# The small layer's squares from the bank, and its two normalisations on VectorE

## The chip, the cores and the metric

The kernel runs on the 8 cores of one Trainium2 chip. Each core takes 4 of the 32 batches and computes them alone, with no exchange between cores. A core has a matrix engine (TensorE, PE in the profile; PEld is its weight load), VectorE (DVE), ScalarE (ACT), GpSimd (POOL), and SyncE (SP), which here issues the loads. The metric is the device time of one execution, in microseconds (us): that of the slowest core. Lower is better.

## The reference

Two layers, each a cross attention and a feed-forward part with residuals. The first attention is a linear one of small width ("the small layer" here with its feed-forward part, a routed low-rank product); the second is a full attention with 32 heads.

```
def _layernorm(x, axis=-1, eps=1e-05):
    m = jnp.mean(x, axis=axis, keepdims=True)
    v = jnp.var(x, axis=axis, keepdims=True)
    return (x - m) / jnp.sqrt(v + eps)
...
    out = jnp.einsum('bcn,oc->bon', out, Wo) + bo[None, :, None]          # _L0_xattn_ref
    norm = jnp.maximum(jnp.sqrt(jnp.sum(out * out, axis=1, keepdims=True)), 1e-12)
    return out / norm * g * np.sqrt(DIM)
...
    x = x + _L0_xattn_ref(_layernorm(x, axis=-1), ctx_4096, ctx_4096, ...)
    x = x + _L0_ffn_ref(_layernorm(x, axis=-1), ...)       # normalised y
    x = x + _L1_xattn_ref(_layernorm(x, axis=-1), ctx_4096, ctx_4096, ...)   # normalised z
    x = x + _L1_ffn_ref(_layernorm(x, axis=-1), ...)
```

The change touches the squares of `out` (whose sums make `norm`) and the two layer normalisations called y (ahead of the routed feed-forward part) and z (ahead of the second attention).

## The kernel before

Each core holds its 256 rows of x as two pairs p = 0, 1 (128 rows x 512 columns each, `xres`). The work is cut into named steps, and for each engine an order list written out by hand (`PE_ORDER`, `ACT_ORDER`, `POOL_ORDER`, `DVE_ORDER`) says in which order its steps run; `in_order` issues them so. A step begins with waits on semaphores that other steps raise, and an engine that waits does nothing else: the steps behind it in its list stay behind it.

The small layer of pair p is one chain of steps. PE's `output` (L476) writes the bank op, called `op0` in the code. ACT's `store_output` (L799) adds the bias and writes `obuf`, which raises `o_stored`; ACT's `square` (L805) squares `obuf` into `sq`; PE's `sum_squares` (L488) adds them over each batch; DVE's `bound_sum` (L1162), POOL's `inverse_norm` (L1007), ACT's `widen` (L812) and PE's `widen_norm` (L496) spread the inverse norm. DVE's `first_residual` (L1172 to L1178) scales `obuf`, adds it to x and takes mean and variance (`ymom`). POOL's `y_root` calls `inverse_root` (L221 to L224): add epsilon, power of -0.5, times the mean, times -1. ACT's `normalise_y` (L819) then applies scale and bias to x. PE transposes it (`transpose_y`, L504), and the feed-forward steps follow: `copy_y`, `router_and_low` (L513), `router_logits`, `scale_low`, `transpose_low`, `copy_low`, `ffn_output` (L525). DVE's `second_residual` (L1200 to L1204) adds the result and takes the statistics of z; POOL's `z_root`, ACT's `normalise_z` (L845), PE's `transpose_z` (L531), ACT's `z_high` (L851) and DVE's `z_low` (L1209) give the two parts of the latent rows with which the second layer's products (`queries`, `keys_values`) begin.

Between these steps the same engines work on the context's keys and values for the 8 groups of the second layer: ACT and DVE split the weights (`weights`, L792 and L1222), PE multiplies (`context_project`, L1379 to L1381 in `three_products`), ACT takes squares and the high part (`context_evacuate`, L872 and L876), POOL the root (`context_root`, L1025 and L1028), DVE the low part and the scaled keys (`context_values`, L1230; `context_scale`, L1240), PE transposes them (`context_keys`, L538) and ACT stores them (`context_keys`, L859). `context_project` of group 2 uses the bank op and waits for `o_stored` of pair 0. `context_keys` of PE waits for `context_scale`, and `context_project` of groups 6 and 7 for ACT's copy of groups 4 and 5.

Where the lists matter here, PE's reads

```
    widen_norm:1 transpose_z:0 context_keys:4 context_project:6 transpose_y:1 context_keys:5 router_and_low:1 queries:0
```

in one line (in the file it is broken differently), and earlier `context_project:2 sum_squares:0`, `context_project:4 context_keys:3`, and later `context_project:7 keys_values:0 context_keys:6 transpose_z:1 transpose_queries:0 transpose_keys:0 keys_values:1`.

SP issues the loads in its own order: the weights of the second layer's output are asked for once `ystats_ready` has come twice, those of the further groups when the buffers before them are used up.

Of the kernel before, what the change touches and what calls it, by code (L numbers as in the profile page):

```python
# [93 lines left out]
    exp_k:1.1.1 copy_q:0.3.0 copy_q:0.3.1 kq_high:0.1 kq_high:0.2 kq_high:0.3 exp_k:1.2.0 exp_k:1.2.1  # L94
    store_output:0 exp_q:1.1 exp_q:1.2 square:0 copy_k:1.1.0 exp_k:1.3.0 exp_k:1.3.1 copy_k:1.1.1
    context_evacuate:2 weights:3 copy_q:1.0.0 copy_q:1.0.1 widen:0 context_keys:2 weights:4 copy_k:1.2.0
    copy_k:1.2.1 exp_q:1.3 context_evacuate:3 copy_q:1.1.0 copy_q:1.1.1 weights:5 normalise_y:0 context_keys:3
    copy_k:1.3.0 copy_k:1.3.1 copy_y:0 copy_g:1 copy_q:1.2.0 router_exp:0 copy_q:1.2.1 copy_q:1.3.0 copy_q:1.3.1
    copy_low:0 context_evacuate:4 weights:6 store_output:1 square:1 widen:1 context_evacuate:5 normalise_z:0
    context_keys:4 z_high:0 normalise_y:1 weights:7 copy_y:1 router_exp:1 context_evacuate:6 context_keys:5  # L100
    copy_low:1 kq_high:1.0 kq_high:1.1 square_queries:0 kq_high:1.2 context_evacuate:7 wo_high:0.0 evacuate:0
    normalise_z:1 kq_high:1.3 z_high:1 copy_queries:0 wo_high:0.1 wo_high:0.2 copy_keys:0 wo_high:0.3 evacuate:1
    context_keys:6 square_queries:1 evacuate:2 kq_high:2.0 kq_high:2.1 exp_scores:0 square_queries:2 context_keys:7
    copy_queries:1 copy_keys:1 copy_keys:2 kq_high:2.2 probs_high:0 evacuate:3 exp_scores:1 square_queries:3
    kq_high:2.3 attended_high:0 copy_queries:2 probs_high:1 wo_high:1.0 wo_high:1.1 wo_high:1.2 kq_high:3.0
    exp_scores:2 evacuate:4 square_queries:4 kq_high:3.1 wo_high:1.3 copy_queries:3 copy_keys:3 attended_high:1
    evacuate:5 kq_high:3.2 kq_high:3.3 exp_scores:3 probs_high:2 square_queries:5 copy_queries:4 copy_keys:4
    kq_high:4.0 wo_high:2.0 wo_high:2.1 wo_high:2.2 attended_high:2 evacuate:6 probs_high:3 copy_keys:5 wo_high:2.3
    kq_high:4.1 square_queries:6 evacuate:7 exp_scores:4 copy_queries:5 attended_high:3 kq_high:4.2 kq_high:4.3
    copy_keys:6 square_queries:7 copy_queries:6 probs_high:4 exp_scores:5 evacuate:8 kq_high:5.0 kq_high:5.1  # L110
    wo_high:3.0 wo_high:3.1 wo_high:3.2 wo_high:3.3 attended_high:4 kq_high:5.2 probs_high:5 copy_keys:7
    kq_high:5.3 square_queries:8 exp_scores:6 evacuate:9 copy_queries:7 attended_high:5 copy_keys:8
    square_queries:9 copy_queries:8 exp_scores:7 probs_high:6 evacuate:10 kq_high:6.0 kq_high:6.1 wo_high:4.0
    wo_high:4.1 wo_high:4.2 exp_scores:8 square_queries:10 copy_keys:9 kq_high:6.2 copy_queries:9 attended_high:6
    evacuate:11 probs_high:7 kq_high:6.3 copy_keys:10 square_queries:11 copy_queries:10 exp_scores:9 probs_high:8
    evacuate:12 attended_high:7 wo_high:4.3 copy_keys:11 square_queries:12 copy_queries:11 exp_scores:10
# [94 lines left out]
def semaphores(nc, stack, names):  # L211
# [1155 lines left out]
def pair_of(t, p):  # L1367

    return t[:, p, :]
# [217 lines left out]
```

## Time and profile before

| | us |
|---|---|
| median of 3 runs | 280.81 (279.47 to 280.86) |
| the profiled execution | 278.12 |
| its span on the slowest core (core 7) | 275.9 |
| spans of the 8 cores | 274.4 to 275.9 |
| busy of core 7: PE, DVE, ACT, POOL | 256.1, 182.9, 187.7, 153.2 |
| mean granted clock of PE, all cores | 0.993 to 0.994 |

The page has the busy time of each engine, the span in 40 slices of 6.9 us (digits are tenths), the chain of work that ended last, and groups of instructions by line. Busy time of PE is a time in which products stream or wait closely behind each other; a stop is shown in the timeline by a bracket, [idle before <-what ended it]. A granted clock of 1.00 is 2.4 GHz, of 0.50 it is 1.2 GHz.

### The profile page before, as it was taken

The page shows a single profiled execution, that of the slowest core. Times are in us where ns is not written, and L with a number is a line of the kernel's source. Part 1 is how long each engine was busy: PE and PEld are TensorE (multiplying, and loading weights), DVE is VectorE, ACT ScalarE, POOL GpSimd, SP SyncE. Part 2 cuts the span into 40 slices and gives each one's busy share as a digit, 9 for nine tenths or more (in the row PEclk, how much of TensorE's full clock was granted, in tenths as well). Part 3 has the DMA queues.
Part 4 walks back from the last instruction along what each step waited for, and adds up shares of the span by engine and source line. Part 5 has one row for each costly group of instructions (what it writes and reads, how often), then busy time and mean ns, then how long its engine had stood idle before and what let it go on. Part 6 is the DMA issues. An engine that isn't in the chain of part 4 may idle for free.

```text
span 275.9 us, 5107 instructions; the slowest of 8 cores (274.4 to 275.9 us)
## 1 busy us (share of the span) xinstructions
PE 256.1 (93%) x1716; PEld 211.1 (77%) x1716; DVE 182.9 (66%) x333; ACT 187.7 (68%) x503; POOL 153.2 (56%) x180
## 2 busy tenths in 40 slices
PE   5699999999986996988999999999999999999795
PEld 5366766599845875877888898888988898888573
DVE  0699999879247446456767754854865586776854
ACT  2276999998654578389788679758755958566500
POOL 1106541665808059688899588847863773423631
PEclk9999999999999998999999999999999999999999
DMA  4999600000000830563455433281207222482002
GB/s 130 274 295 327 234 2 1 2 0 2 2 0 2 245 138 0 151 229 118 138 151 208 151 117 114 71 245 68 80 1 207 101 76 76 102 280 77 5 0 76
DMA packets 9530, 31.03 MB, mean 112 GB/s; under 512 B 1568, under 2 KB 1824, under 8 KB 9504
## 3 DMA queue, kind: packets, MB, share of 16 engines
q1 hardware_dynamic: 9216, 30.17, 35.0%
q10 hardware_dynamic: 288, 0.52, 0.8%
q8 instruction: 14, 0.23, 0.3%
q14 instruction: 12, 0.10, 0.1%
HBM read 30.17 MB, written 0.52 MB: 111 GB/s over the span
## 4 chain that ended last, share of the span: by engine, by line
PE 83%; DVE 4%; POOL 4%; ACT 3%; DMA 3%; issue 2%; SPq 0%; ACTq 0%; POOLq 0%
PE op L1379 5%; PE op L1380 5%; PE op L1381 5%; PE tqp L1379 5%; PE tqp L1381 5%; PE tqp L1380 5%; PE kp L636 5%; PE kp L407 3%; PE qp L1379 3%; PE gmp L442 3%; PE qp L1381 3%; PE qp L1380 3%; PE op L476 3%; PE gmp L1379 3%; PE op L566 3%; PE qp L396 3%
## 5 line engine op out<-in xcount | busy, mean ns | idle before, releaser
L1034 POOL TENSOR_TENSOR l_wkq<-raw_kq,l_wkq 128x768 fp32r<-128x768 f32 x32 | 59.2, 1866 | 15.6 <-ACT l_wkq L887 15.6
L887 ACT ACTIVATE l_wkq<-raw_kq 128x768 fp32r<-128x768 f32 x32 | 26.2, 845 | 2.3 <-DMA raw_kq<-in_l_w 2.0
L1059 POOL TENSOR_TENSOR p_norm<-p_exp,prec 128x512 f32<-128x512 f32 x16 | 17.8, 1113 | 17.6 <-DVE prec L1293 16.5
L1379 PE MATMUL op<-l_wkq,latent_t 128*128 128x512 f32 x64 | 26.5, 414 | 0.9 <-issue 0.9
L1379 PE MATMUL tqp<-l_wo,oT 128*128 128x512 f32 x64 | 25.9, 405 | 1.1 <-issue 0.9
L1380 PE MATMUL op<-l_wkq,latent_t 128*128 128x512 f32 x64 | 25.4, 397 | 0.0
L1381 PE MATMUL op<-l_wkq,latent_t 128*128 128x512 f32 x64 | 25.2, 394 | 0.0
L1381 PE MATMUL tqp<-l_wo,oT 128*128 128x512 f32 x64 | 25.2, 393 | 0.0
L1380 PE MATMUL tqp<-l_wo,oT 128*128 128x512 f32 x64 | 25.1, 392 | 0.0
L1000 POOL TENSOR_TENSOR qn<-qn,qrec 128x1024 f32<-128x1024 f32 x8 | 16.8, 2106 | 13.2 <-DVE qrec L1140 13.2
L942 ACT ACTIVATE p_exp<-kp,bias 128x128 f32<-128x128 f32 x64 | 22.7, 375 | 0.2
L1271 DVE TENSOR_REDUCE q_ss<-q_sq 128x4 f32<-128x512 f32 x16 | 10.9, 684 | 15.0 <-ACT q_sq L915 14.9
L1379 PE MATMUL gmp<-l_wkq,latent_t 128*128 128x256 f32 x64 | 19.2, 301 | 0.5 <-DVE ks L1265 0.4
L1381 PE MATMUL gmp<-l_wkq,latent_t 128*128 128x256 f32 x64 | 18.4, 288 | 0.0
L1380 PE MATMUL gmp<-l_wkq,latent_t 128*128 128x256 f32 x64 | 18.4, 288 | 0.0
L915 ACT ACTIVATE q_sq<-op 128x512 f32<-128x512 f32 x16 | 9.6, 601 | 12.1 <-PE op L1381 12.1
L1041 POOL TENSOR_TENSOR q_r<-q_ms,consts 128x4 f32<-128x4 f32 x16 | 17.0, 1065 | 1.3
L957 ACT ACTIVATE oT<-qp 128x512 fp32r<-128x512 f32 x16 | 9.6, 598 | 10.9 <-PE qp L1381 9.2
L770 ACT ACTIVATE kexp<-kp,knmax 128x512 f32<-128x512 f32 x16 | 10.9, 696 | 8.0 <-DVE knmax L1121 8.0
L1306 DVE TENSOR_TENSOR oT<-qp,oT 128x512 fp32r<-128x512 f32 x16 | 11.0, 688 | 7.6 <-ACT oT L957 7.5
L1313 DVE TENSOR_TENSOR xres<-tqp,xres 128x512 f32<-128x512 f32 x16 | 11.0, 686 | 6.1 <-PE tqp L1381 6.0
L1379 PEld LDWEIGHTS tqp<-l_wo,oT 128*128 128x128 f32 x64 | 12.0, 188 | 3.9 <-issue 1.2
(257 smaller groups left out, 793.9 us busy)
## 6 DMA issues: line engine op xcount, KB each, us to landing
raw_kq<-in_l_w SPq DMA_DIRECT2D x16, 768.0 KB, 6.8
raw_kv<-in_l_w SPq DMA_DIRECT2D x8, 512.0 KB, 12.9
obuf<-in_l_w SPq DMA_DIRECT2D x8, 512.0 KB, 4.1
raw_wo<-in_l_w SPq DMA_DIRECT2D x8, 512.0 KB, 4.8
raw_kq<-in_f_wq SPq DMA_DIRECT2D x3, 256.0 KB, 5.9
raw_kq<-in_f_sc SPq DMA_DIRECT2D x3, 256.0 KB, 7.7
xres<-in_x SPq DMA_DIRECT2D x2, 256.0 KB, 6.2
cn<-in_ctx SPq DMA_DIRECT2D x2, 256.0 KB, 7.7
```

Of the source, the lines that this page charges most:

```text
L636: mm = nc.tensor.matmul(sp_[:, at:at + P], qT[:, b, half * P:(half + 1) * P], keys(i, b), start=True, stop=True)
L887: nc.scalar.activation(kq(group, 0, q * KQ_PIECE, KQ_PIECE), raw_piece(raw_kq, q, KQ_PIECE), ACT.Copy).then_inc(S["kq_high"], 1)
L942: last = nc.scalar.activation(pe_[:, a, :], sp_[:, a * P:(a + 1) * P], ACT.Exp, bias=bias[:, a:a + 1], accum_out=psum_[:, a:a + 1])
L1000: nc.gpsimd.tensor_tensor(heads(qn[:, :, j, :]), heads(qn[:, :, j, :]), spread(qrec[:, p, :, j, :], L0_DH), ALU.mult).then_inc(S["q_norm"], 1)
L1034: nc.gpsimd.tensor_tensor(kq(group, 1, q * KQ_PIECE, KQ_PIECE), raw_piece(raw_kq, q, KQ_PIECE), plain(kq(group, 0, q * KQ_PIECE, KQ_PIECE) ...
L1041: return nc.gpsimd.tensor_tensor(root[:], mean[:], consts[:, 0:n], ALU.pow)
L1059: nc.gpsimd.tensor_tensor(pn[:], pe_[:], spread(prec[:], P), ALU.mult).then_inc(S["p_normed"], 1)
L1306: nc.vector.tensor_tensor(by_batch(oT[:, 1, :, :]), by_head(op), plain(by_batch(oT[:, 0, :, :])), ALU.subtract).then_inc(S["o_split"], 1)
L1313: nc.vector.tensor_tensor(at, yp, at, ALU.add).then_inc(S["y_added"], 1)
L1379: nc.tensor.matmul(out, stationary[0], moving[0], start=first, stop=False)
L1380: nc.tensor.matmul(out, stationary[0], moving[1], start=False, stop=False)
L1381: return nc.tensor.matmul(out, stationary[1], moving[0], start=False, stop=last)
```

## The change

The squares are taken by ACT directly from the bank op, with the bias, and the step comes ahead of the store. The store keeps its work but stands later: for pair 0 behind the two exponentials `exp_q:1.1` and `exp_q:1.2`, for pair 1 directly behind the square. `normalise_y` and `normalise_z` leave ACT; they become one DVE instruction each, which subtracts the mean and multiplies by the inverse deviation. They stand directly behind `first_residual` and `second_residual` of their pair. `y_root` and `z_root` stop behind the power, so POOL does two operations for each in place of four; `u_root`, at the kernel's end, still does four. PE's and POOL's lists stay as they are.

```
 ACT_ORDER
-    exp_k:1.1.1 copy_q:0.3.0 copy_q:0.3.1 kq_high:0.1 kq_high:0.2 kq_high:0.3 exp_k:1.2.0 exp_k:1.2.1
-    store_output:0 exp_q:1.1 exp_q:1.2 square:0 copy_k:1.1.0 exp_k:1.3.0 exp_k:1.3.1 copy_k:1.1.1
+    exp_k:1.1.1 copy_q:0.3.0 copy_q:0.3.1 kq_high:0.1 kq_high:0.2 kq_high:0.3 exp_k:1.2.0 exp_k:1.2.1 square:0
+    exp_q:1.1 exp_q:1.2 store_output:0 copy_k:1.1.0 exp_k:1.3.0 exp_k:1.3.1 copy_k:1.1.1 context_evacuate:2
...
-    copy_low:0 context_evacuate:4 weights:6 store_output:1 square:1 widen:1 context_evacuate:5 normalise_z:0
-    context_keys:4 z_high:0 normalise_y:1 weights:7 copy_y:1 router_exp:1 context_evacuate:6 context_keys:5
+    weights:6 square:1 store_output:1 widen:1 context_evacuate:5 context_keys:4 z_high:0 weights:7 copy_y:1
+    router_exp:1 context_evacuate:6 context_keys:5 copy_low:1 kq_high:1.0 kq_high:1.1 square_queries:0 kq_high:1.2
...
 DVE_ORDER
-    first_residual:0 context_values:3 context_scale:3 reciprocal_k:1 sum_q:1.3 reciprocal_q:1.3 router_logits:0
-    scale_low:0 scale_mix:1 weights:5 context_values:4 weights:6 bound_sum:1 second_residual:0 first_residual:1
-    context_scale:4 context_values:5 context_scale:5 z_low:0 weights:7 router_logits:1 scale_low:1
-    second_residual:1 context_values:6 sum_queries:0 context_values:7 context_scale:6 values_low:0 wo_low:0.0
+    first_residual:0 normalise_y:0 context_values:3 context_scale:3 reciprocal_k:1 sum_q:1.3 reciprocal_q:1.3
+    router_logits:0 scale_low:0 scale_mix:1 weights:5 context_values:4 weights:6 bound_sum:1 second_residual:0
+    normalise_z:0 first_residual:1 normalise_y:1 context_scale:4 context_values:5 context_scale:5 z_low:0 weights:7
+    router_logits:1 scale_low:1 second_residual:1 normalise_z:1 context_values:6 sum_queries:0 context_values:7
...
+def inverse_deviation(nc, chain, mom, r, consts):
+
+    chain.link(nc.gpsimd.tensor_tensor(r[:, 0:1], mom[:, 1:2], consts[:, LN_COL:LN_COL + 1], ALU.add))
+    return nc.gpsimd.tensor_tensor(r[:, 1:2], r[:, 0:1], consts[:, 0:1], ALU.pow)
+
 def inverse_root(nc, chain, mom, r, consts):
-    chain.link(nc.gpsimd.tensor_tensor(r[:, 0:1], mom[:, 1:2], consts[:, LN_COL:LN_COL + 1], ALU.add))
-    chain.link(nc.gpsimd.tensor_tensor(r[:, 1:2], r[:, 0:1], consts[:, 0:1], ALU.pow))
+    chain.link(inverse_deviation(nc, chain, mom, r, consts))
...
             def store_output(p):
+                act.wait_ge(S["sq_done"], p + 1)
+                nc.scalar.activation(pair_of(obuf, p), op0, ACT.Identity, bias=bo[:]).then_inc(S["o_stored"], 1)
+
+            def square(p):
                 if p == 0:
                     act.wait_ge(S["f_in"], 80)
                 act.wait_ge(S["o_done"], p + 1)
-                nc.scalar.activation(pair_of(obuf, p), op0, ACT.Identity, bias=bo[:]).then_inc(S["o_stored"], 1)
-            def square(p):
-                act.wait_ge(S["o_stored"], p + 1)
                 at_least(act, S["ss_done"], p)
-                nc.scalar.activation(sq[:], pair_of(obuf, p), ACT.Square).then_inc(S["sq_done"], 1)
+                nc.scalar.activation(sq[:], op0, ACT.Square, bias=bo[:]).then_inc(S["sq_done"], 1)
...
-                inverse_root(nc, chain, ymom, yr, consts).then_inc(S["yr_ready"], 1)
+                inverse_deviation(nc, chain, ymom, yr, consts).then_inc(S["yr_ready"], 1)
...
-                inverse_root(nc, chain, zmom, zr, consts).then_inc(S["zr_ready"], 1)
+                inverse_deviation(nc, chain, zmom, zr, consts).then_inc(S["zr_ready"], 1)
...
+                dve.wait_ge(S["o_stored"], p + 1)
                 dve.wait_ge(S["rp_done"], p + 1)
...
+            def normalise_y(p):
+                dve.wait_ge(S["yr_ready"], p + 1)
+                at_least(dve, S["zt_done"], p)
+                nc.vector.tensor_scalar(yn[:], pair_of(xres, p), ymom[:, 0:1], yr[:, 1:2], ALU.subtract,
+                                        ALU.mult).then_inc(S["yn_ready"], 1)
+
+            def normalise_z(p):
+                dve.wait_ge(S["zr_ready"], p + 1)
+                dve.wait_ge(S["yt_done"], p + 1)
+                nc.vector.tensor_scalar(zn[:], pair_of(xres, p), zmom[:, 0:1], zr[:, 1:2], ALU.subtract,
+                                        ALU.mult).then_inc(S["zn_ready"], 1)
```

## Rows read from the trace of the kernel before

**Rows 1.** The page of core 7: engines, slices (share of the DMA engines), the chain.

```profile
PE 256.1 (93%) x1716; PEld 211.1 (77%) x1716; DVE 182.9 (66%) x333; ACT 187.7 (68%) x503; POOL 153.2 (56%) x180
...
DMA  4999600000000830563455433281207222482002
...
PE 83%; DVE 4%; POOL 4%; ACT 3%; DMA 3%; issue 2%; SPq 0%; ACTq 0%; POOLq 0%
```

**Rows 2.** Timeline of PE, core 7: start us, length us, engine line op out<-in, [idle before].

```profile
53.63 0.36 PE L1379 MATMUL op<-kv_high,kv_low 128*128 128x256 f32 x1
...
68.37 0.38 PE L538 MATMUL op<-ident,context_ks 128*128 128x128 f32 x2
...
76.34 3.65 PE L476 MATMUL op<-qT,mT 128*64 128x512 f32 x16 [0.67 <-ACT qT L740]
...
81.43 1.05 PE L488 MATMUL tqp<-same_batch,sq 128*128 128x2 f32 x8 [0.38 <-ACT sq L805]
...
87.63 0.66 PE L531 MATMUL kp<-ident,normalised 128*128 128x128 f32 x4 [1.78 <-ACT normalised L845]
88.72 0.44 PE L538 MATMUL qp<-ident,context_ks 128*128 128x128 f32 x2 [0.43 <-DVE context_ks L1240]
89.72 0.38 PE L1379 MATMUL qp<-kv_high,kv_low 128*128 128x256 f32 x1 [0.56 <-ACT kT_last L859]
...
92.68 0.60 PE L504 MATMUL tqp<-ident,normalised 128*128 128x128 f32 x4
```

**Rows 3.** Timeline of ACT, core 7, around the stores, squares and one normalisation.

```profile
51.03 0.69 ACT L799 ACTIVATE obuf<-op,l_bo 128x512 f32<-128x512 f32 x1 [0.36 <-PE op L476]
...
53.52 0.62 ACT L805 ACTIVATE sq<-obuf 128x512 f32<-128x512 f32 x1
...
80.03 0.69 ACT L799 ACTIVATE obuf<-op,l_bo 128x512 f32<-128x512 f32 x1 [1.41 <-PE op L476]
80.75 0.63 ACT L805 ACTIVATE sq<-obuf 128x512 f32<-128x512 f32 x1
...
86.78 0.80 ACT L845 ACTIVATE normalised<-xres,zr 128x512 f32<-128x512 f32 x1
```

**Rows 4.** Timeline of DVE, core 7, at the kernel's start: the first normalisation.

```profile
7.69 0.18 DVE L1091 BATCH_NORM_AGGREGATE moments<-stats 128x2 f32<-128x6 f32 x1
...
8.81 0.55 DVE L1096 TENSOR_SCALAR xn<-xres,moments,rstd 128x512 f32<-128x512 f32 x1 [0.95 <-POOL rstd L994]
```

**Rows 5.** Timeline of DVE, core 7, behind the residuals.

```profile
66.23 0.18 DVE L1178 BATCH_NORM_AGGREGATE ymom<-ystats 128x2 f32<-128x6 f32 x1
...
67.39 0.42 DVE L1240 TENSOR_TENSOR context_ks<-op,context_r 128x256 f32<-128x256 f32 x1
...
88.14 0.18 DVE L1178 BATCH_NORM_AGGREGATE ymom<-ystats 128x2 f32<-128x6 f32 x1
...
88.24 0.43 DVE L1240 TENSOR_TENSOR context_ks<-qp,context_r 128x256 f32<-128x256 f32 x1
...
103.88 0.86 DVE L1230 TENSOR_TENSOR v_last<-qp,v_last 64x256 fp32r<-64x256 f32 x2 [1.16 <-ACT v_last L876]
```

**Rows 6.** Timeline of POOL, core 7: one of the operations that go.

```profile
85.28 0.19 POOL L223 TENSOR_TENSOR zr<-zmom,zr 128x1 f32<-128x1 f32 x1
```

**Rows 7.** The page's groups: busy us, mean ns of one, idle before.

```profile
L915 ACT ACTIVATE q_sq<-op 128x512 f32<-128x512 f32 x16 | 9.6, 601 | 12.1 <-PE op L1381 12.1
...
L1313 DVE TENSOR_TENSOR xres<-tqp,xres 128x512 f32<-128x512 f32 x16 | 11.0, 686 | 6.1 <-PE tqp L1381 6.0
```

**Rows 8.** Windows, core 0, then core 7; the clock stands behind POOL's count.

```profile
89.00:92.50 3.50, 3.49 (x16) 3.49 (x17) 2.27 (x3) 2.09 (x3) 0.05 (x1) 0.52 0.89 220
...
108.00:111.50 3.50, 3.39 (x15) 3.27 (x15) 0.41 (x2) 2.87 (x8) 2.79 (x3) 0.54 0.21 46
```

**Rows 9.** Timeline of PE, core 0: first product of context_project:6, and the next step.

```profile
89.01 0.52 PE L1379 MATMUL qp<-kv_high,kv_low 128*128 128x256 f32 x1 [0.56 <-ACT kT_last L859]
...
93.48 0.60 PE L504 MATMUL tqp<-ident,normalised 128*128 128x128 f32 x4
```

More of the change, by code:

```diff
@@ L103 @@
[L103 to L112, printed above, removed]
@@ L123 @@
-    exp_scores:15 attended_high:14 probs_high:15 f1_high:0 f1_high:1 f1_high:2 f1_high:3 attended_high:15 u_high:0
-    u_high:1
+    exp_k:1.1.1 copy_q:0.3.0 copy_q:0.3.1 kq_high:0.1 kq_high:0.2 kq_high:0.3 exp_k:1.2.0 exp_k:1.2.1 square:0
+    exp_q:1.1 exp_q:1.2 store_output:0 copy_k:1.1.0 exp_k:1.3.0 exp_k:1.3.1 copy_k:1.1.1 context_evacuate:2
+    weights:3 copy_q:1.0.0 copy_q:1.0.1 widen:0 context_keys:2 weights:4 copy_k:1.2.0 copy_k:1.2.1 exp_q:1.3
+    context_evacuate:3 copy_q:1.1.0 copy_q:1.1.1 weights:5 context_keys:3 copy_k:1.3.0 copy_k:1.3.1 copy_y:0
@@ new lines @@
+    copy_g:1 copy_q:1.2.0 router_exp:0 copy_q:1.2.1 copy_q:1.3.0 copy_q:1.3.1 copy_low:0 context_evacuate:4
+    weights:6 square:1 store_output:1 widen:1 context_evacuate:5 context_keys:4 z_high:0 weights:7 copy_y:1
+    router_exp:1 context_evacuate:6 context_keys:5 copy_low:1 kq_high:1.0 kq_high:1.1 square_queries:0 kq_high:1.2
+    context_evacuate:7 wo_high:0.0 evacuate:0 kq_high:1.3 z_high:1 copy_queries:0 wo_high:0.1 wo_high:0.2
+    copy_keys:0 wo_high:0.3 evacuate:1 context_keys:6 square_queries:1 evacuate:2 kq_high:2.0 kq_high:2.1
@@ L813, in widen @@
                                      ACT.Copy).then_inc(S["rwide_ready"], 1)
-            def normalise_y(p):
-                act.wait_ge(S["yr_ready"], p + 1)
-                at_least(act, S["zt_done"], p)
-                nc.scalar.activation(yn[:], pair_of(xres, p), ACT.Identity, bias=yr[:, 2:3],
-                                     scale=yr[:, 1:2]).then_inc(S["yn_ready"], 1)
             def copy_y(p):
@@ L839, in copy_low @@
                                      scale=FFN_HEADS * FFN_SCALING).then_inc(S["lt_copied"], 1)
-            def normalise_z(p):
-                act.wait_ge(S["zr_ready"], p + 1)
-                act.wait_ge(S["yt_done"], p + 1)
-                nc.scalar.activation(zn[:], pair_of(xres, p), ACT.Identity, bias=zr[:, 2:3],
-                                     scale=zr[:, 1:2]).then_inc(S["zn_ready"], 1)
             def z_high(p):
@@ L975, in _ @@
                 "store_output": store_output,
-                "square": square, "widen": widen, "normalise_y": normalise_y, "copy_y": copy_y, "router_exp": router_exp,
-                "copy_low": copy_low, "normalise_z": normalise_z, "z_high": z_high,
+                "square": square, "widen": widen, "copy_y": copy_y, "router_exp": router_exp,
+                "copy_low": copy_low, "z_high": z_high,
                 "context_evacuate": context_evacuate, "context_keys": context_keys,
@@ L1355, in _ @@
                 "reciprocal_k": reciprocal_k, "scale_mix": scale_mix, "bound_sum": bound_sum,
-                "first_residual": first_residual, "router_logits": router_logits, "scale_low": scale_low,
+                "first_residual": first_residual, "normalise_y": normalise_y, "normalise_z": normalise_z,
+                "router_logits": router_logits, "scale_low": scale_low,
                 "second_residual": second_residual, "z_low": z_low, "context_low": context_low, "weights": weights,
```

91 lines of the change are left out of this document (49 added, 42 removed).

## The prediction

> **What bounds the kernel now.** I read the page first: TensorE (PE) is busy for 93% of the span, the chain that ended last is 83% PE, and the DMA engines move nothing from about 35 to 90 us, so no load is being waited for there [rows 1]. Then I went through the timeline of each engine between 44 and 115 us, where the small layer runs; core 7, the slowest, is meant unless another is named. PE has almost no idle time from 53.6 us to 76 us, and then several short stops, each with its releaser: 0.67, 0.38, 1.78, 0.43 and 0.56 us between 76 and 90 us [rows 2]. From about 115 us on PE hardly ever waits. So an edit pays or costs only by what it does to those stops, and by any new stop that it makes in the stretch where PE has none. Everything lost or won before 115 us goes straight to the end.
>
> **What the edit does to the queues.** Every engine takes its steps strictly in the order lists, so the question for each moved step is who stands behind it. Four things change: the squares come before the store on ScalarE (ACT); four normalisations leave ACT; the same four enter VectorE's (DVE) list, each directly behind the step that makes its statistics; and GpSimd (POOL) does two small operations for each instead of four.
>
> **A, the store behind the exponentials.** Before, store_output:0 ran at 51.03 us, two exp_q followed, and square:0 ran at 53.52 us [rows 3]. The two swap places. The store frees the bank op for context_project:2, whose first product began at 53.63 us, straight behind PE's transposes [rows 2]. Now the store starts at 53.52 and takes 0.69 us [rows 3], ends at 54.21, and PE starts about 0.06 us behind an ACT end (square ended at 81.38, PE went on at 81.43 [rows 2, 3]): 54.27. That is 54.27 - 53.63 = **+0.64 us**. The earlier square wins nothing here, because sum_squares:0 stands behind context_project:2 on PE. The new square, from the bank and with a bias, is not in the trace: a plain square from a bank takes 0.60 us [rows 7], an Identity with two per-partition operands 0.80 [rows 3]; I take the store's 0.69, the nearest form. A lies between 0.55 and 0.75.
>
> **The price of one normalisation on DVE.** The trace has this very sequence at the kernel's start: statistics at 7.69 (0.18 us), two POOL operations, then the subtract-and-scale of 128x512 at 8.81, 0.55 us long [rows 4]. From the end of the statistics to the end of the scale: 8.81 + 0.55 - 7.87 = 1.49 us, of which 0.94 is DVE standing still, with all that is queued behind it. If the next instruction overlaps the tail by 0.1 us it is 1.39. The two POOL operations saved (0.19 us each [rows 6]) shorten a path on which POOL's answer had not been last; from now on it is.
> The Trainium skill (VectorE: DVE Perf Modes, The perf-mode tier table) holds that fp32 tensor_scalar between SBUF operands runs at twice the rate of tensor_tensor. The row here shows 0.55 us against 0.69 for a tensor_tensor of the same 512 columns [rows 4, 7], less than that. By the rule's half, 0.34 us, the price would be 1.28 and the three terms below together some 0.5 us smaller.
>
> **B, context_scale:3.** In the new list normalise_y:0 stands between first_residual:0 and context_values:3, context_scale:3. Statistics were at 66.23 and context_scale:3 ended at 67.81 [rows 5]; PE's context_keys:3, which needs it, began at 68.37 [rows 2]. With A and the price, context_scale:3 ends at 67.81 + 0.64 + 1.49 = 69.94, PE starts at 69.99, and PE alone would have been there at 68.37 + 0.64 = 69.01: **+0.98 us** (0.85 to 1.1). The normalised y itself is early, but nobody was waiting for it. ACT, rid of its normalisation, only waits longer for the same PE step.
>
> **C, the stretch from 80 to 93 us.** Here the change has its gain. square:1 takes the store's slot at 80.03, sq is ready 0.7 us sooner, and PE's stop of 0.38 us before sum_squares:1 goes [rows 2, 3]: **-0.38**. Also normalise_z:0 runs on DVE right when z_root:0 answers, about 84.9 to 85.4, instead of on ACT from 86.78 to 87.58 behind context_evacuate:5 [rows 3], so PE's stop of 1.78 us before transpose_z:0 goes too. But what is late next is context_keys:4, the step behind it on PE: it waits for context_scale:4, which stood directly behind first_residual:1 (88.14, then 88.24 [rows 5]) and now has normalise_y:1 ahead of it. Its end moves from 88.67 to 88.67 - 0.38 + 1.49 = 89.78, PE's step from 88.72 to 89.83, and context_project:6 with it: **net +1.11 us** (0.95 to 1.15). The 1.78 us are not won; they become part of one long stop of about 3.7 us.
>
> **D, the last normalisation.** normalise_z:1 enters DVE's list ahead of context_values:6 and costs 1.49 us there, a little more if POOL is still in kq_low:1.0. DVE had 1.16 us of idle time before context_values:7 at 103.88 [rows 5], which covers most; the rest, 0.33, pushes the unbroken DVE work up to z_low:1, on which keys_values:1 waits. ACT, 0.8 us less loaded there, gives z_high:1 some tenths back, but z_low:1 is held by DVE's order. **+0.3 us** (0 to 0.6).
>
> **E, the clock.** In the before trace each of the 8 cores has exactly one short stretch at a granted clock of 0.5 (1.2 GHz), and full clock (2.4 GHz) around it: cores 0, 1, 2, 3 and 5 around 89 to 92 us, behind PE's stops between 85 and 89 us; cores 4, 6 and 7 around 108 to 111, behind the stops between 104 and 108 (one core of each kind stands in [rows 8]). Core 0 needed 93.48 - 89.01 = 4.47 us for context_project:6, core 7 at full clock 92.68 - 89.72 = 2.96 [rows 2, 9]: a stretch costs 1.5 us where it falls on products. The change takes products away from the first place: the stretch between the last product of context_project:5 and the first of context_project:6 grows from 4.3 (85.4 to 89.72) to about 5.8 us. The second place stays as it is. So a core may now meet both. Bounds: -0.5 us (each core again once, and more of it on a stop) to +1.5 us (a core pays twice in full; the slowest core makes the time). I take **+0.5**, the middle, since one core of eight suffices, but part of the first slow stretch will now lie on PE's stop.
>
> **Sum.** 0.64 + 0.98 + 1.11 + 0.3 + 0.5 = 3.5 us. The profiled execution took 278.12 us, 275.9 of them span; it would become 281.6. The median of the three runs is 280.81, 2.7 us above the profiled one; the edit adds to either alike: 280.81 + 3.5 = **284.3 us**, 1.2% slower. What runs behind 115 us is unchanged, and loads come no later for it: the output weights are asked for when y's second statistics are ready, which in C comes 0.38 us sooner relative to PE.
>
> **The rivals.**
> 1. *Two slow stretches in full.* If the slowest core meets a low clock at both places and both fall on products, E is 1.5: 280.81 + 3.0 + 1.5 = 285.3. For it: the first stop is longer than the one that already caught five cores, and the second is as long as the one that caught the other three. Against it: none of eight cores met both before. The Trainium skill (TensorE: Matmul & The Clock Gate, HAM oscillation — how this bites in real kernels) says that a wait long enough brings the clock down again at every recurrence, not once; by that this rival is the likelier, the trace so far shows one per core.
> 2. *Not slower: the delays are swallowed.* One mechanism: the later stops of PE (0.67 us at 76.34 and those after) are set by something that keeps its own time, a load or a queue not fed by PE, so that a PE later by A + B + C just waits less there. It decides once the stops behind the delays sum to more than them; they do (0.67 + 0.38 + 1.78 + 0.43 + 0.56 = 3.8 us [rows 2]). Then the time stays at 280.8. Against it: each stop's releaser is an ACT or DVE row that itself follows a PE row, and no DMA runs there [rows 1, 2].
> 3. *One slow stretch per core, and cheap normalisations.* E is 0 or below and the price is 1.28: 280.81 + 0.64 + 0.8 + 0.9 + 0.1 = 283.2, with E at -0.5 282.7.
> That the edit doesn't do what it says is hardly open: same shapes, same sources, and half of POOL's operations is what the new helper issues.
>
> **How the numbers follow.** Forecast 0.5, rival 1 0.2, rival 3 0.2, rival 2 0.1. The range reaches from below rival 3 to above rival 1: 282.3 to 285.7; rival 2 lies outside it. About 0.5% (1.4 us) is what a measurement of this kernel can tell from no change. Slower by more takes the forecast, rival 1 and nearly all of rival 3: 0.87; within it 0.10 (rival 2, and the low end of rival 3); faster 0.03, since even with B, C's loss and D gone only 0.38 us is won.
>
> **What would show it.** A: PE idle before context_project:2, released by ACT's store, about 0.4 to 0.65 us. B: PE idle before context_keys:3 near 70 us. C: no stop before sum_squares:1 and transpose_z, and 3 to 4 us before context_keys:4, released by DVE. E: the granted clock of each core around 91 and 110 us. Wrong would be: no new stop between 54 and 76 us, or normalise rows on DVE that start without the 0.9 us of standing still ahead of them.

## The result, and the profile after

The changed kernel takes 285.08 us in the median against 280.77 for the kernel before, run beside it on the same chip: a ratio of 1.0171, with an interval of 1.0124 to 1.0218. The medians differ by 4.3 us where 3.5 were forecast; by the ratio it is 4.8, and its interval reaches from 3.5 to 6.1. Two of its five executions, 302.85 and 319.76 us, had cores of one die at a mean granted clock of 0.80 to 0.89 and are left out of the ratio. The profiled execution took 283.81 us with a span of 281.7 (core 6); core 7, which the rows of before come from, has 281.4.

The page of core 6, engines, answers to [rows 1]. DVE has four instructions more, ACT four less, POOL eight less, and PE is busy for 2 us more with the same 1716 matmuls.

```profile
PE 258.0 (92%) x1716; PEld 212.9 (76%) x1716; DVE 186.6 (66%) x337; ACT 185.5 (66%) x499; POOL 151.7 (54%) x172
```

The timeline of PE on core 7 after the change, the steps of [rows 2] and the two transposes behind them:

```profile
53.17 0.38 PE L1386 MATMUL op<-kv_high,kv_low 128*128 128x256 f32 x1 [0.37 <-ACT obuf L802]
...
70.50 0.44 PE L543 MATMUL op<-ident,context_ks 128*128 128x128 f32 x2 [2.42 <-DVE context_ks L1246]
...
80.14 3.65 PE L481 MATMUL op<-qT,mT 128*64 128x512 f32 x16 [0.67 <-ACT qT L745]
...
84.69 0.95 PE L493 MATMUL tqp<-same_batch,sq 128*128 128x2 f32 x8
...
88.99 0.66 PE L536 MATMUL kp<-ident,normalised 128*128 128x128 f32 x4
...
93.45 0.69 PE L543 MATMUL qp<-ident,context_ks 128*128 128x128 f32 x2 [3.81 <-DVE context_ks L1246]
94.71 0.58 PE L1386 MATMUL qp<-kv_high,kv_low 128*128 128x256 f32 x1 [0.57 <-ACT kT_last L850]
...
99.48 0.60 PE L509 MATMUL tqp<-ident,normalised 128*128 128x128 f32 x4
...
112.28 0.44 PE L543 MATMUL qp<-ident,context_ks 128*128 128x128 f32 x2 [1.66 <-DVE context_ks L1246]
...
114.32 0.63 PE L627 MATMUL kp<-ident,qs 128*128 128x128 f32 x4 [1.17 <-DVE qs L1284]
```

Two stops are new, both where the forecast put them: 0.37 us before context_project:2 (released by ACT's store) and 2.42 us before context_keys:3 (released by DVE). The stops of 0.38 us before sum_squares:1 and 1.78 us before transpose_z:0 are gone, and the stop before context_keys:4 has grown from 0.43 to 3.81 us. All eight cores show 2.41 or 2.42 us at the second place and 3.77 to 3.81 at the third.

The timeline of DVE on core 7: the four normalisations and the context scalings behind them.

```profile
66.93 2.12 DVE L1176 TENSOR_SCALAR normalised<-xres,ymom,yr 128x512 f32<-128x512 f32 x1 [0.95 <-POOL yr L222]
...
70.02 0.42 DVE L1246 TENSOR_TENSOR context_ks<-op,context_r 128x256 f32<-128x256 f32 x1
...
88.39 0.55 DVE L1183 TENSOR_SCALAR normalised<-xres,zmom,zr 128x512 f32<-128x512 f32 x1 [1.00 <-POOL zr L222]
...
92.52 0.55 DVE L1176 TENSOR_SCALAR normalised<-xres,ymom,yr 128x512 f32<-128x512 f32 x1 [0.94 <-POOL yr L222]
92.98 0.42 DVE L1246 TENSOR_TENSOR context_ks<-qp,context_r 128x256 f32<-128x256 f32 x1
...
108.98 0.55 DVE L1183 TENSOR_SCALAR normalised<-xres,zmom,zr 128x512 f32<-128x512 f32 x1 [0.94 <-POOL zr L222]
```

Three of the four cost what [rows 4] gave: 0.94 to 1.00 us of standing still, then 0.55. The first one takes 2.12 us, on every core. What POOL does meanwhile, timeline of core 7:

```profile
66.34 0.56 POOL L222 TENSOR_TENSOR yr<-yr,consts 128x1 f32<-128x1 f32 x1
66.86 1.90 POOL L991 TENSOR_TENSOR qn<-qn,qrec 128x1024 f32<-128x1024 f32 x1
```

POOL answers the root of y and in the same breath starts normalise_q:1.2, a multiply of 128x1024 that ends at 68.76. DVE's normalisation was issued at 66.93 and ends at 69.05, some 0.3 us behind it.

The clock, in the windows of core 7 (granted clock behind POOL's count):

```profile
71.50:75.00 3.50, 3.50 (x29) 3.17 (x29) 0.40 (x2) 1.71 (x3) 2.99 (x2) 0.51 0.00 0
91.50:98.50 7.00, 4.48 (x19) 4.08 (x20) 4.15 (x8) 1.91 (x3) 0.75 (x2) 0.53 0.82 290
108.00:111.50 3.50, 2.62 (x23) 2.42 (x21) 2.47 (x7) 2.21 (x10) 3.02 (x8) 1.00 0.00 0
```

Before, core 7 had its one stretch at 1.2 GHz at 108 to 112 us [rows 8]. Now it has one behind the new stop at 70 us and one that is twice as long, from within the stop before 93 us on, and none at 108. All eight cores are low somewhere between 91 and 99 us, five of them for some 7 us; five are low at 71 to 75; none at 108.

Start times of the same instructions in the two profiled executions, us, and how far each is shifted:

| step | core 7 before | after | shift | core 0 before | after | shift |
|---|---|---|---|---|---|---|
| ACT, first step behind output:0 | 51.03 | 49.96 | -1.07 | 50.32 | 51.44 | +1.12 |
| context_project:2 | 53.63 | 53.17 | -0.46 | 52.92 | 54.65 | +1.73 |
| context_keys:3 | 68.37 | 70.50 | +2.13 | 67.65 | 71.98 | +4.33 |
| output:1 | 76.34 | 80.14 | +3.80 | 75.62 | 80.00 | +4.38 |
| context_keys:4 | 88.72 | 93.45 | +4.73 | 88.01 | 93.31 | +5.30 |
| transpose_y:1 | 92.68 | 99.48 | +6.80 | 93.48 | 98.68 | +5.20 |
| transposes of qs (L627) | 107.28 | 114.32 | +7.04 | 108.08 | 113.53 | +5.45 |
| end of span | 275.9 | 281.4 | +5.5 | 275.1 | 280.5 | +5.4 |

The first line is how far each core was before anything of the change could act. From there the steps of the shift are, on core 7: 0.61, 2.59, 1.67, 0.93, 2.07, 0.24, -1.54, together 6.57; on core 0: 0.61, 2.60, 0.05, 0.92, -0.10, 0.25, -0.05, together 4.28. The two agree to 0.01 us on four of them, which are the edit: 0.61 + 2.59 + 0.93 + 0.24 = 4.37. They differ on the other three, which lie where core 7 is at the low clock in one execution or the other. Core 0 has one stretch of 3.5 us in both, so its 4.28 us are the edit's without the clock.

### The profile page after: what moved, and what is told of

It reads as the page before. It is cut to its first block, busy times and chain, and to the rows that moved or that the text cites. A ratio compares the mean times of both kernels' runs of the same rounds, so it can differ in the third digit from the quotient of the medians.

```text
span 281.7 us, 5100 instructions; the slowest of 8 cores (279.7 to 281.7 us)
## 1 busy us (share of the span) xinstructions
PE 258.0 (92%) x1716; PEld 212.9 (76%) x1716; DVE 186.6 (66%) x337; ACT 185.5 (66%) x499; POOL 151.7 (54%) x172
## 4 chain that ended last, share of the span: by engine, by line
PE 55%; DVE 4%; POOL 4%; issue 2%; ACT 1%; POOLq 0%; ACTq 0%
PE tqp L1386 5%; PE tqp L1388 5%; PE tqp L1387 5%; PE op L1386 5%; PE op L1387 5%; PE op L1388 5%; PE kp L641 5%; PE gmp L1386 2%; PE gmp L1387 2%; PE gmp L1388 2%; PE kp L627 2%; PE qp L653 2%; PE qp L1386 2%; POOL l_wkq L1025 2%; PE qp L1387 2%
## 5 line engine op out<-in xcount | busy, mean ns | idle before, releaser
L1386 PE MATMUL gmp<-l_wkq,latent_t 128*128 128x256 f32 x64 | 18.7, 293 | 0.4 <-DVE ks L1271 0.4
L1387 PE MATMUL gmp<-l_wkq,latent_t 128*128 128x256 f32 x64 | 17.9, 279 | 0.0
L1388 PE MATMUL gmp<-l_wkq,latent_t 128*128 128x256 f32 x64 | 17.9, 279 | 0.0
L941 ACT ACTIVATE pT<-qp 128x512 fp32r<-128x512 f32 x16 | 9.6, 599 | 7.8 <-PE qp L653 4.5
```

The source lines that it names most:

```text
L1386: nc.tensor.matmul(out, stationary[0], moving[0], start=first, stop=False)
L1387: nc.tensor.matmul(out, stationary[0], moving[1], start=False, stop=False)
L1388: return nc.tensor.matmul(out, stationary[1], moving[0], start=False, stop=last)
```

## The experiments

Theory: the loss is three delays on PE by order (A the late store, B and C the two y normalisations ahead of a context scaling), B being large because the normalisation on DVE waits for an operation of POOL. Rival: the delays matter little by themselves and the low clock that they bring about makes the loss, so that mending one only moves it. Ratios are to the kernel before, on the same chip.

**store_next** takes A away.

```diff
 ACT_ORDER of the changed kernel
-    square:0 exp_q:1.1 exp_q:1.2 store_output:0
+    square:0 store_output:0 exp_q:1.1 exp_q:1.2
```

> The changed kernel, with store_output:0 moved up to stand directly behind square:0, ahead of the two exponentials (term A undone). Theory: context_project:2 finds its bank free, PE's stop of 0.36 us before it (0.64 us from start to start) goes, and PE reaches the later steps 0.6 us sooner; the kernel takes about 0.6 us less than the changed one, 1.015 of the time before, the rest of the loss stays. Rival (the stop costs nothing, as later stops take it up): the stop goes and the time stays at 1.017, with the stop before context_keys:3 longer by 0.6 us.

Measured: 284.28 us, ratio 1.0152 (1.0101 to 1.0203). PE has no stop before context_project:2; the others stand, as the timeline of PE on core 0 shows:

```profile
70.04 0.44 PE L542 MATMUL op<-ident,context_ks 128*128 128x128 f32 x2 [2.42 <-DVE context_ks L1245]
...
91.37 0.69 PE L542 MATMUL qp<-ident,context_ks 128*128 128x128 f32 x2 [3.80 <-DVE context_ks L1245]
```

The place of A is shown. Its size is not: 0.6 us is less than the two intervals can tell apart.

**pool_early** takes POOL's long operation out of the way of the first normalisation.

```diff
 POOL_ORDER of the changed kernel
-    normalise_q:1.1 context_root:3 y_root:0 normalise_q:1.2
+    normalise_q:1.1 normalise_q:1.2 context_root:3 y_root:0
```

> The changed kernel, with one step moved on GpSimd: normalise_q:1.2 stands ahead of context_root:3 and y_root:0 instead of behind them, so that no long GpSimd operation runs while VectorE does normalise_y:0. Theory (VectorE's subtract-and-scale from SBUF to SBUF stands still while a GpSimd operation of 128x1024 runs, and ends only behind it): the normalise_y:0 row shrinks from 2.12 to about 0.55 us, PE's stop before context_keys:3 from 2.42 to about 0.9 us, and the low clock behind that stop (71 to 75 us, on five of the cores) goes; the kernel takes about 1.5 to 2.5 us less than the changed one, 1.008 to 1.012 of the time before. Rival (the instruction is slow by itself there, with its two operands just made, or waits for something else): the row stays at 2.1 us and the time at 1.017.

Measured: 284.7 us, ratio 1.0144 (1.0067 to 1.0221). Timeline of POOL on core 0:

```profile
60.17 5.53 POOL L991 TENSOR_TENSOR qn<-qn,qrec 128x1024 f32<-128x1024 f32 x2
```

of DVE on core 0:

```profile
64.94 1.30 DVE L1166 TENSOR_TENSOR xres<-xres,obuf 128x512 f32<-128x512 f32 x1
...
68.14 0.55 DVE L1176 TENSOR_SCALAR normalised<-xres,ymom,yr 128x512 f32<-128x512 f32 x1 [0.94 <-POOL yr L222]
```

and of PE on core 0:

```profile
70.14 0.44 PE L543 MATMUL op<-ident,context_ks 128*128 128x128 f32 x2 [1.45 <-DVE context_ks L1246]
```

The normalisation is back at 0.55 us, so it was POOL's operation that held it. PE's stop falls by 0.97 us and not by 1.57: the operation now runs beside the residual's add, which takes 1.30 us instead of 0.69 and ends at 66.24, 0.54 us behind POOL's 65.70. So part of the wait has moved to an earlier operation. The time does not decide: the expected 1.008 to 1.012 lies within the interval, and so does the change's own 1.0171. No core is low at 71 to 75 us any more, but six of eight are low for some 7 us between 88 and 99, and core 7 for as long a second time at 111 to 119: it ends at 282.1 us, the other seven at 278.1 to 280.4 (cores 0 and 5, with two short stretches, at 280.0 and 280.4). For the slowest core of this run the rival fits.

**y_behind** takes B and C away together.

```diff
 DVE_ORDER of the changed kernel
-    normalise_y:0 context_values:3 context_scale:3
+    context_values:3 context_scale:3 normalise_y:0
...
-    normalise_y:1 context_scale:4 context_values:5 context_scale:5
+    context_scale:4 context_values:5 context_scale:5 normalise_y:1
```

> The changed kernel, with normalise_y:0 behind context_scale:3 and normalise_y:1 behind context_scale:5 on VectorE; everything else as changed. Theory (the loss is what stands behind the normalisations in VectorE's list): the stops before context_keys:3 (2.42 us) and context_keys:4 (3.8 us) shrink to under 0.3 and to about 2.2 us; y for pair 0 comes late by some tenths, as normalise_y:0 still ends behind GpSimd's normalise_q:1.2 (its row about 1.5 to 2 us). Of the loss A and about 0.3 us stay, and C turns to -0.4: about 1.002 to 1.006 of the time before. Rival (VectorE's added work itself costs, wherever it stands): at least 1.010.

Measured: 281.02 us, ratio 1.0032 (1.0000 to 1.0063). No stop before context_keys:3. Timeline of PE on core 1:

```profile
88.32 0.44 PE L541 MATMUL qp<-ident,context_ks 128*128 128x128 f32 x2 [2.30 <-DVE context_ks L1244]
```

and of DVE on core 1:

```profile
67.77 1.77 DVE L1174 TENSOR_SCALAR normalised<-xres,ymom,yr 128x512 f32<-128x512 f32 x1
```

The first normalisation still waits for POOL (1.77 us), but nobody waits behind it. So of the change's 1.7% all but 0.3% hangs on where two instructions stand in DVE's list. In this run cores 1, 2 and 4, with one low stretch of 3.5 us, end at 275.5 to 276.0 us, and cores 0, 6 and 7, with two of 7 us, at 279.0 to 279.6: the clock makes a difference of 3.0 to 4.1 us between single cores.

**first_y_behind** moves the first of the two alone.

```diff
 DVE_ORDER of the changed kernel
-    normalise_y:0 context_values:3 context_scale:3
+    context_values:3 context_scale:3 normalise_y:0
```

> The changed kernel with only the first y normalisation moved, behind context scaling 3 on DVE. Theory: the stop before context_keys:3 is gone and the one before context_keys:4 stays 3.8 us; of the 4.1 us that moving both gave, 2.4 to 2.9 us: 282.2 us, ratio 1.005 to 1.010. Rival (with the first stop mended, PE only comes to the second one earlier and waits longer there): the stop before context_keys:4 grows to 5 us or more, ratio 1.012 or more.

Measured: 286.5 us against 283.55 on this chip, ratio 1.0095 (1.0052 to 1.0139). The stop before context_keys:3 is gone, that before context_keys:4 stays 3.77 to 3.80 us. With the ratios of the change and of y_behind, B is worth about 0.8% and C about 0.6%; the intervals are about as wide as these values, so the sizes are better read from the table of shifts.

**split_q** cuts POOL's operation in two, to ask how DVE is held up.

```diff
 normalise_q of the changed kernel
-                nc.gpsimd.tensor_tensor(heads(qn[:, :, j, :]), heads(qn[:, :, j, :]),
-                                        spread(qrec[:, p, :, j, :], L0_DH), ALU.mult).then_inc(S["q_norm"], 1)
+                parts = [slice(b, b + 1) for b in range(2)] if (p, j) == (1, 2) else [slice(0, 2)]
+                for b in parts:
+                    last = nc.gpsimd.tensor_tensor(heads(qn[:, b, j, :]), heads(qn[:, b, j, :]),
+                                                   spread(qrec[:, p, b, j, :], L0_DH), ALU.mult)
+                last.then_inc(S["q_norm"], 1)
```

> The changed kernel with the one operation on POOL that runs beside the first y normalisation (the third normalisation of queries, 128x1024) cut into two of 128x512 at the same place. What is asked is how that normalisation on DVE is held up: 2.12 us instead of 0.55. Theory (DVE waits until POOL's operation has ended, the whole of it, and goes in between two): it takes 1.2 to 1.5 us, as POOL's first half ends some 0.95 us after its start, and POOL's second half starts late or takes about 1.5 us, as it waits in its turn; the stop before context_keys:3 falls by about the same, to 1.5 to 1.8 us. Rival (the two share the memory's ports and both go on at a lower rate as long as POOL works): 2.0 to 2.2 us as before, whatever the cut.

Timeline of DVE on core 0:

```profile
69.97 1.26 DVE L1179 TENSOR_SCALAR normalised<-xres,ymom,yr 128x512 f32<-128x512 f32 x1 [0.96 <-POOL yr L222]
```

and of POOL on core 0:

```profile
69.91 2.23 POOL L993 TENSOR_TENSOR qn<-qn,qrec 128x512 f32<-128x512 f32 x2
```

The normalisation takes 1.26 us (on all eight cores) and PE's stop falls to 1.56. POOL's two halves take 1.05 and 1.22 us, 2.23 from start to end, where the whole took 1.90. So DVE waits for the end of one operation and goes in between; that the second half waits in its turn fits its 1.22 us. The rival, a shared rate, would have left 2.0 to 2.2. The Trainium skill (SBUF — State Buffer, SBUF: two separate sides) states this: the port pair that DVE and GpSimd share is an exclusive lock for a whole instruction, whoever starts first. The trace agrees, with 2.12, 1.26 and 0.55 us for the same instruction behind a whole, a half and no operation of POOL.

**two_inputs** writes the y normalisations in another form.

```diff
 normalise_y of the changed kernel
-                nc.vector.tensor_scalar(yn[:], pair_of(xres, p), ymom[:, 0:1], yr[:, 1:2], ALU.subtract,
-                                        ALU.mult).then_inc(S["yn_ready"], 1)
+                nc.vector.scalar_tensor_tensor(yn[:], pair_of(xres, p), ymom[:, 0:1],
+                                               yr[:, 1:2].to_broadcast([P, pair_of(xres, p).shape[-1]]),
+                                               ALU.subtract, ALU.mult).then_inc(S["yn_ready"], 1)
```

> The changed kernel with the y normalisations written as a scalar-tensor-tensor operation, the inverse deviation as a second tensor spread along the row, in place of the form with two scalars. Theory (what waits is any DVE operation with a second stream from SBUF while POOL reads): the first still ends behind POOL's operation, 2.1 to 2.4 us, and the undisturbed one takes 0.69 to 0.75 instead of 0.55. Rival (only the form with two scalars, which runs at a higher rate, is held up): the first takes 0.7 to 1.3 us and the stop before context_keys:3 falls to 1.1 to 1.7 us.

Timeline of DVE on core 0:

```profile
69.21 2.38 DVE L1176 SCALAR_TENSOR_TENSOR normalised<-xres,ymom,yr 128x512 f32<-128x512 f32 x1 [0.96 <-POOL yr L222]
...
93.42 0.75 DVE L1176 SCALAR_TENSOR_TENSOR normalised<-xres,ymom,yr 128x512 f32<-128x512 f32 x1 [0.94 <-POOL yr L222]
```

It waits as well, and costs 0.2 us more undisturbed. The form is no way out; the place in POOL's list or in DVE's is. Split_q ran once, at 286.91 us, and two_inputs twice, at 290.65 and 291.62, where the kernel before takes 283.55 on this chip; without an interval, only their rows are read.

**squares_alone** puts only the squares' part into the kernel before, and **norms_alone** is the changed kernel without it.

```diff
 squares_alone, the kernel before (waits that move along left out); norms_alone undoes the same lines in the changed one
-                act.wait_ge(S["o_stored"], p + 1)
-                nc.scalar.activation(sq[:], pair_of(obuf, p), ACT.Square).then_inc(S["sq_done"], 1)
+                act.wait_ge(S["o_done"], p + 1)
+                nc.scalar.activation(sq[:], op0, ACT.Square, bias=bo[:]).then_inc(S["sq_done"], 1)
 ACT_ORDER
-    store_output:0 exp_q:1.1 exp_q:1.2 square:0 ... store_output:1 square:1
+    square:0 exp_q:1.1 exp_q:1.2 store_output:0 ... square:1 store_output:1
```

> The kernel before, with the squares' part alone: taken from the bank with the bias, ahead of the store, in the places of the changed order; the normalisations stay on ScalarE with four GpSimd operations. Theory: PE's stop before context_project:2 costs 0.64 us, the stop of 0.38 us before sum_squares:1 goes, all else as before: +0.26 us, 1.000 to 1.002 of the time before, so that this part of the change is near nothing. Rival (the squares from the bank slow PE or ScalarE by themselves, or A is swallowed): 1.005 or more, or below 0.999.

> The changed kernel with the squares and stores as in the kernel before: only the normalisations are on DVE. Theory: no stop before context_project:2 beyond 0.37 us, the stop before context_keys:3 stays 2.4 us, and before context_keys:4 PE stops 3.4 to 3.8 us with about 0.4 more before sum_squares; 284.5 us, ratio 1.010 to 1.020. The squares part alone gave 1.0005, so nearly all of the change's cost should be here. Rival (the two parts cost only together, through the clock): 282 us or less.

Measured: squares_alone 279.98 us, ratio 1.0005 (0.9969 to 1.0041); norms_alone 286.86 us, ratio 1.0214 (1.0155 to 1.0274). Timeline of PE, squares_alone, core 1:

```profile
53.59 0.39 PE L1379 MATMUL op<-kv_high,kv_low 128*128 128x256 f32 x1 [0.36 <-ACT obuf L796]
...
86.95 0.66 PE L530 MATMUL kp<-ident,normalised 128*128 128x128 f32 x4 [1.78 <-ACT normalised L844]
```

and norms_alone, core 0:

```profile
71.07 0.44 PE L542 MATMUL op<-ident,context_ks 128*128 128x128 f32 x2 [2.42 <-DVE context_ks L1245]
...
84.18 1.05 PE L492 MATMUL tqp<-same_batch,sq 128*128 128x2 f32 x8 [0.38 <-ACT sq L809]
...
93.01 0.44 PE L542 MATMUL qp<-ident,context_ks 128*128 128x128 f32 x2 [3.76 <-DVE context_ks L1245]
```

The squares' part stands still for 0.36 us in one place (0.6 from start to start, A) and is rid of 0.38 in another, and its time shows no difference; the loss is in the normalisations, as far as 0.4% can tell. That norms_alone measures slower than the whole change, and above the expected 1.010 to 1.020, lies within the two intervals.

**all_mended** joins store_next, pool_early and y_behind.

> The changed kernel with three steps put elsewhere in the orders: the first store directly behind its squares on ACT, the first queries' normalisation on POOL (128x1024) ahead of the context root, and both y normalisations on DVE behind the context scalings that they held up (behind 3 and behind 5). Theory (the added time is what the two new DVE operations and the late store hold up): no stop of PE before context_project:2 nor before context_keys:3, the stop before context_keys:4 falls from 3.8 to about 2.3 us, and the y normalisation takes 0.55 us, since POOL's long operation lies before it; 280.3 us, ratio to the kernel before 0.995 to 1.005, and cores with one stretch at the low clock end at about 275.3 us. Rival (the time is set by how long the core with the worst clock stays low, and each stop mended brings it down at another place): 281.5 us or more, with the worst core at two double stretches.

Measured: 281.36 us, ratio 0.9999 (0.9961 to 1.0038). One stop of 2.30 to 2.34 us before context_keys:4 is left of the new ones, in place of 0.38, 1.78 and 0.43 before [rows 2]. The first normalisation takes 0.54 us. The expected 280.3 us counts from another chip; the kernel before takes 281.36 on this one too. So with the same instructions in another order the whole loss is gone, and nothing is won that the interval shows: 0.38 + 1.78 + 0.43 = 2.59 us of stops against 2.33.

**root_after** and **root_before** go for that last stop, in all_mended and in the kernel before: context tile 4's sums are ready over 7 us before POOL takes them, behind a norm that waits for the small layer's output.

```diff
 POOL_ORDER
-    inverse_norm:1 z_root:0 context_root:4
+    context_root:4 inverse_norm:1 z_root:0
 DVE_ORDER: context_scale:4 directly behind weights:6
 ACT_ORDER: context_keys:4 directly behind widen:1
 PE_ORDER
-    context_project:5 widen_norm:1 transpose_z:0 context_keys:4 context_project:6
+    context_project:5 context_keys:4 widen_norm:1 context_project:6 transpose_z:0
```

> The kernel with those three steps moved, and also what PE waits for in the long stop: the root of context tile 4 ahead of the norms' square roots on POOL, its scaling behind weights 6 on DVE, its transpose directly behind the products of tile 5 on PE and its copy ahead of tile 5's on ACT, and the products of tile 6 ahead of the transpose of z. Theory (the stop of 3.8 us is only order: the sums of tile 4 are there 7 us before POOL takes them, behind work that waits for the output of the small layer): the stop before context_keys:4 is under 0.5 us and the stop before the transpose of z goes as well, 277.5 us, ratio 0.985 to 0.992; the low clock behind that stop is gone, and with it the spread between cores. Rival (PE is starved there by the chain of the small layer, so the stop only moves to the transposes of z and y): a stop of 2 us or more before one of these, 280 us. Second rival: the stop goes, but the low clock comes at another place and the worst core keeps its span: 279.5 to 280.5 us.

> The kernel before the change with the same move of context tile 4 and of the products of tile 6, and nothing of the change. Theory: the stops before sum_squares (0.4), the transpose of z (1.8), context_keys:4 (0.4) and the products of tile 6 (0.56) shrink to one of about 0.4 to 0.8 us, 2.3 us less: 278 us, ratio 0.988 to 0.995, which leaves at most 0.5 us between this kernel and the one with the change and all moves. Rival (the stops of the kernel before keep nothing waiting, since what comes behind is bound by the other engines): 280 us, ratio 0.998 to 1.003.

Measured: root_after 279.37 us, ratio 0.993 (0.9902 to 0.9959); root_before 279.62 us, ratio 0.9941 (0.991 to 0.9972). Timeline of PE, root_after, core 5, whose clock is not low within its span:

```profile
88.62 0.66 PE L505 MATMUL tqp<-ident,normalised 128*128 128x128 f32 x4 [0.75 <-DVE normalised L1172]
...
89.98 1.19 PE L514 MATMUL tqp<-ffn_in,wide 128*128 128x136 f32 x8 [0.49 <-ACT wide L820]
```

root_before, core 0:

```profile
81.37 1.05 PE L485 MATMUL tqp<-same_batch,sq 128*128 128x2 f32 x8 [0.38 <-ACT sq L802]
...
91.05 0.66 PE L501 MATMUL tqp<-ident,normalised 128*128 128x128 f32 x4 [1.39 <-ACT normalised L816]
...
92.49 1.19 PE L510 MATMUL tqp<-ffn_in,wide 128*128 128x136 f32 x8 [0.56 <-ACT wide L823]
```

The stop before context_keys:4 was only order. With it gone the change has an advantage at last: 0.75 + 0.49 = 1.24 us of stops against 0.38 + 1.39 + 0.56 = 2.33. From output:1 to the transposes of qs that makes 1.0 us, 28.56 on core 5 of root_after against 29.55 on cores 0 and 6 of root_before; their spans are 270.6 us (core 5) and 272.2 (core 6, at full clock to 271). Root_before itself fell short of what was expected of its stops: the kernel before needs 30.94 us for that stretch, so 1.4 us go and not 2.3. The median shows no advantage, since one core sets it: core 1 of root_after, at the low clock from 104.5 to 111 us, ends at 278.1. It also has four stretches of 4 to 5.5 us at a granted clock of 0.82 to 0.83 (from 20, 140, 163 and 183 us on), which core 4, with the long low stretch alone, has not: that one ends at 275.7. The window of that stretch in root_after on core 1 (columns as above; the granted clock is 0.51):

```profile
104.50:111.00 6.50, 4.57 (x21) 4.18 (x22) 4.49 (x11) 3.22 (x7) 5.88 (x7) 0.51 0.18 46
```

and on core 5, at full clock, where PE does twice as many instructions in it:

```profile
104.50:111.00 6.50, 6.50 (x45) 5.90 (x46) 2.56 (x7) 3.97 (x11) 4.96 (x6) 1.00 0.43 130
```

Both kernels beat the one before by 0.6 to 0.7%; between the two no difference is measured. Of what was expected of root_after its second rival comes nearest (279.5 to 280.5 us; 279.37 measured): the stop is gone, and the time is set by which core meets a lower clock, and how long.

## Why the prediction was right or wrong

Sign, place and most sizes hold; by the medians the time came out 0.8 us above the forecast. Step by step, with the shifts of the table:

- **A, forecast +0.64:** 0.61 on both cores, released by ACT's store. Right, and store_next removes the stop.
- **The price of one normalisation, 1.49 us, and B, +0.98:** this is the step that failed. The price was taken from one place [rows 4], where POOL had nothing queued behind its answer. It holds for three of the four, where POOL has only operations of 128x2, or none, behind the answer. At the first y, POOL's list goes straight on to normalise_q:1.2, and DVE waits for that to end: 2.12 us in place of 0.55. B is 2.59 us, 1.61 more than forecast and outside its bounds of 0.85 to 1.1, and the 1.57 us that the instruction is longer are nearly the whole of that. The warning stood in the trace of before. Its timeline of POOL on core 0:

```profile
59.28 2.68 POOL L1000 TENSOR_TENSOR qn<-qn,qrec 128x1024 f32<-128x1024 f32 x1
```

and of DVE on core 0:

```profile
59.04 1.16 DVE L1222 TENSOR_TENSOR kv_low<-raw_kv,kv_high 128x1024 fp32r<-128x1024 f32 x1
```

POOL's operation, 1.90 us at the first y, took 2.68 where a DVE operation had begun 0.24 us ahead of it. The prediction looked at what is queued behind the new instruction on DVE, and not at what POOL does while it runs; only in D does it allow for a POOL that is still at work, and there as a late answer. By the Trainium skill's rule (VectorE: DVE Perf Modes, The perf-mode tier table), weighed in the prediction, the undisturbed scale would by estimate have taken 0.34 us; the traces do not agree, with 0.54 to 0.55 wherever it ran undisturbed in this form.

- **C, net +1.11, as one stop of about 3.7:** 0.93, just under its bounds, with a stop of 3.77 to 3.81. The reading that the 1.78 us are not won, as context_keys:4 is late next, is what the trace shows, and root_after shows that part of them is to be had once that step is moved too.
- **D, +0.3:** 0.24 and 0.25, so the size holds, but the path was another. The prediction had it through z_low:1 and keys_values:1. PE shows it earlier, in its waits for DVE before context_keys:6 and the transposes of qs, which were, in the timeline of PE on core 7 before:

```profile
105.13 0.44 PE L538 MATMUL qp<-ident,context_ks 128*128 128x128 f32 x2 [1.33 <-DVE context_ks L1240]
105.96 0.66 PE L531 MATMUL tqp<-ident,normalised 128*128 128x128 f32 x4 [0.40 <-ACT normalised L845]
107.28 0.63 PE L622 MATMUL kp<-ident,qs 128*128 128x128 f32 x4 [0.66 <-DVE qs L1278]
```

  Now they are 1.66 and 1.17 us, and the 0.40 before transpose_z:1 is gone. That the size came out is luck.
- **E, +0.5:** the size is not one number: -0.1 us on core 0, 1.67 + 2.07 - 1.54 = +2.2 on core 7. The edit's own terms, 4.37, come to the difference of the medians, 4.3; but with 3.5 to 6.1 us for the loss, what the clock adds on the slowest core stays open between -0.9 and +1.7. On core 0 the delays alone make 4.28 us, so the rival of the experiments, that they matter little by themselves, is false there. The places were half right. The first stretch does get worse, as the longer stop suggested; but cores did not meet both old places. The second place went from three cores to none, and a new one came behind B's stop, which the forecast had at 1 us and not at 2.4.
- **Rival 1 (two stretches in full):** five of eight cores do meet two, at 71 and at 91 us and not at 108. Behind the 3.8 us all eight cores fall, behind the 2.4 us five. The rule of the Trainium skill that was named with it (TensorE: Matmul & The Clock Gate, HAM oscillation — how this bites in real kernels), that a long enough wait brings the clock down each time it recurs, agrees with the first of these rows and in part with the second.
- **Rival 2 (the delays are swallowed):** false. Behind B the shift never shrinks on core 0 by more than 0.1 us.
- **Rival 3 (cheap normalisations):** false, by B, and the other three took 0.55 us and not 0.34. (With 0.34 the three terms would be 3 x 0.21 = 0.63 us smaller, a little more than the 0.5 that the prediction gives.)

So the failed term was too small by 1.6 us, E (as on core 0) and C together too large by 0.7 (0.5 - 0 and 1.11 - 0.93), A and D by 0.1, and 4.3 - 3.5 = 0.8 is what is left. That the total came so close is in part luck.

## What to carry to other kernels

When a step moves to another engine, cost it at each place where it will run and not once: look at what the engine that can hold it up (here POOL, with 2.12 us in place of 0.55) runs in that very window, and in which order its list hands out the answer and the next long operation. An instruction that waits for an answer belongs behind the work that doesn't, and a stop that an edit removes is won only if the step behind it on the same engine is ready too. Where single cores differ by 3 us through their clock, read an edit from the shifts of a core that has the same clock in both runs, and expect the median to follow only in part.

## What the hardware showed that was not expected

- One DVE instruction of 128x512 took 0.55, 1.26, 1.77 or 2.12 us by what POOL had begun before it, and a two-input add 1.30 instead of 0.69; in each case it ended 0.3 to 0.55 us behind POOL's operation or its first half. POOL pays as well when it comes second: 2.68 us instead of 1.90.
- The low clock came behind PE's longer stops or within them, though not on every core: at 2.42 us before context_keys:3 on 11 of 24 cores (the change, store_next, norms_alone), at 2.68 us on 4 of 8 (two_inputs), at 1.43 to 1.56 us at the same place on none of 16 (pool_early, split_q). At 3.8 to 4.0 us before context_keys:4 all 56 cores of these six runs and first_y_behind are low, 37 of them for some 7 us and the others for some 3.5. One long stop is not needed: in the kernel before all eight cores fall once, with no stop of PE over 1.78 us from 76 us on. What decides between the two lengths, and why cores with the same instructions differ, stays open.
